# Graph layer: the dense node stage inside the edge loop, partition halves by parity of the node, TensorE adds x in the output stage

## The edit

The dense stage moves into the edge loop. An iteration now has UN = 8 groups; from iteration LAG = 3 on it also takes one chunk of 64 node pairs through the dense arithmetic, and the last two of 49 chunks follow the loop. Partition half s holds the nodes of parity s. The results use spare columns of the PSUM banks of the MLP. src and sh come in half iterations' pieces, and the gathers read the indices from the loaded tile. The layout of x in device memory follows the parity. `passes` counts one pass more where a window would be late for its chunk. In the output stage TensorE adds x to two of four components by matmuls with a diagonal matrix, GpSimd adds it to the other two, and ScalarE's scaling moves to VectorE.

```diff
+            def step(i, pp):                      # TensorE; p = i * 4 + pp, g = 2 * p
+                layers_ahead(p + 1, ring, 0)
+                radial(p, pp % 2, 0)
+                layer_wait(p + 1, ring, 1)
+                if dense and pp == 1:
+                    linear(i - LAG)               # 8 matmuls 64x64, 64 columns
+                layer(p + 1, ring, 1)
                 if not first(g):
+                    folding(g - 2, 0)
+                    segment_sum(g - 1, 2 * pp - 1 if pp else UN - 1)
+                layer_wait(p + 1, ring, 2)
+                if dense and pp == 3:
+                    outputs(i - LAG)              # 16 matmuls 64x64, 64 columns
+                    pe.wait_ge(o_ready, i - LAG + 1)
+                    pe.sem_inc(tile_gate, 1)
+                layer(p + 1, ring, 2)
+                radial(p, pp % 2, 1)
                 if not first(g):
+                    folding(g - 1, 1)
+                segment_sum(g, 2 * pp)
```

```diff
             def step(i, pp):                      # ScalarE
-                restage(...)                      # copy of idx, twice a pair
+                hidden(p + 1, ring, 0)
+                if dense and pp == 1:
+                    act.wait_ge(mlp_product, p * 3 + 5)
+                    copy_a(i - LAG)
+                hidden(p + 1, ring, 1)
+                if not first(g):
+                    move(g - 1, 1)
+                if dense and pp == 1:
+                    polynomials(i - LAG)          # square, two lines
+                if dense and pp == 3:
+                    act.wait_ge(mlp_product, p * 3 + 6)
+                    copy_o(i - LAG)
+                hidden(p + 1, ring, 2)
+                move(g, 0)
+                if dense and pp == 0:
+                    copy_sums(i - LAG, i * UN)
+                if dense and pp == 3:
+                    measure_o1(i - LAG)
```

```diff
             def gather(i, b):                     # GpSimd
                 pool.wait_ge(prod_ready, g - U + 1)
-                pool.wait_ge(idx_staged, i * U + b + 1)
+                pool.wait_ge(idx_loaded[h], i * 16)
             def iteration(i):                     # VectorE
                 for b in range(UN):
                     step(i, b)
+                    if b == 4:
+                        poly_start(i - LAG)
+                        poly_middle(i - LAG)
+                        poly_end(i - LAG)
+                    if b == 7:
+                        measure_o0(i - LAG)
-    dense_phase(nc, wts, wc0, wc1, x_all, o_all, sums, acc, sem)
```

```diff
             # output stage, TensorE, each of 25 tiles
-            for k in range(COMP):
-                last = nc.tensor.transpose(vector[:, k - 1] if k else y_ps[:, b, :, 0:C], y[:, b, k, :], ident[:, :])
+            for k in range(POOL_COMPS, COMP):
+                nc.tensor.matmul(vector[:, k - 1], o_of(g, k), diag[:, :], start=True, stop=False)
+                nc.tensor.matmul(vector[:, k - 1], x_of(g, k), ident[:, :], start=False, stop=True)
+            pe.wait_ge(y_made, g + 1)
+            for k in range(POOL_COMPS):
+                last = nc.tensor.transpose(vector[:, k - 1] if k else y_ps[:, b, :, 0:C], y[:, b, k, :], ident[:, :])
```

More of the change, by code:

```diff
@@ L364, in edge_phase @@
     quarters = sb("quarters", [P, 2, F])
+    x_t = sb("x_t", [P, 2, COMP, NC])
+    sums = sb("sums", [P, 2, 2 * NC])
+    a = sb("a", [P, COMP, NC])
+    sq = sb("sq", [P, COMP, NC])
+    line = sb("line", [P, 2, NC])
+    vv = sb("vv", [P, NC])
+    q = sb("q", [P, 2, NC])
+    basis = sb("basis", [P, COMP, NC])
+    junk = sb("junk", [P, 3, NC])
     mlp_ps = ctx.enter_context(nc.psum_tensor("mlp_ps", [P, 2, 512], f32))
@@ L390, in edge_phase @@
     added = sem("added")
[L391 to L397, removed]
+    sums_copied = sem("sums_copied")
+    a_ready = sem("a_ready")
+    a_copied = sem("a_copied")
+    squares = sem("squares")
+    lines = sem("lines")
+    poly = sem("poly")
+    b_ready = sem("b_ready")
+    o_ready = sem("o_ready")
+    o_copied = sem("o_copied")
+    o_measured = sem("o_measured")
+    per_pass = [*rbf_loaded, *idx_loaded, *sh_loaded, x_loaded, x_last_loaded, gather_gate, tile_gate, mlp_product,
+                mlp_active, radial_ready, columns_made, onehot_made, shot_made, prod_ready, summed, moved, folded, added,
+                sums_copied, a_ready, a_copied, squares, lines, poly, b_ready, o_ready, o_copied, o_measured]
+    n_passes = nc.values_load(passes[0:1, 0:1], min_val=1, max_val=N // W + 2)
+    with nc.Fori(0, n_passes):
         with nc.Block() as block:
@@ L415, in _, with load_rbf @@
-                for k in range(COMP):
[L416 to L420, removed]
+                def load_rbf(p, ring):
+                    if not first(p, 4):
+                        sp.wait_ge(mlp_product, p * 3 - 5)
+                    sp.dma_start(rbf_t[:, ring, :], rbf[bass.ds(p, 1), :, :].rearrange("a r c -> r (a c)"))\
+                      .then_inc(rbf_loaded[ring], 16)
@@ new lines, in iteration @@
+                def iteration(i):
+                    for pp in range(UN // 2):
+                        load_rbf(i * (UN // 2) + pp + 2, pp % 2)
+                        if pp == 0 and not first(i, LAG):
+                            load_x(i - LAG)
+                        if pp == 1 and not first(i):
+                            load_edges(i, 1)
+                        if pp == UN // 4 + 1:
+                            if isinstance(i, int) and i == ITERATIONS - 1:
+                                load_edges(i + 1, 0, LAST_TILES)
+                            else:
+                                load_edges(i + 1, 0)
@@ L422, in _ @@
+                for i in range(LAG):
+                    iteration(i)
+                with sp.Fori(LAG, ITERATIONS - 1) as i:
+                    iteration(i)
+                iteration(ITERATIONS - 1)
+                sp.dma_start(x_t[:, 1], x_sets[:, :, (CHUNKS - 1) * NC:CHUNKS * NC]).then_inc(x_last_loaded, 16)
+                load_x(CHUNKS - 2)
+                sp.wait_ge(x_loaded, 16 * (CHUNKS - 1))
             @block.scalar
             def _(act):
-                def stage(i, b):
-                    nc.scalar.copy(idx[:, b, :], src_all[:, bass.ds((i * U + b) * G, G)]).then_inc(idx_staged, 1)
@@ L428, in restage, with hidden @@
[L428 to L435, removed]
+                def hidden(p, ring, layer):
+                    act.wait_ge(mlp_product, p * 3 + layer + 1)
+                    o = hid[:, layer] if layer < 2 else r3[:, ring]
@@ L466, in _, with copy_sums @@
-                for b in range(U):
-                    stage(0, b)
+                    nc.scalar.activation(quarters[:, ring, :], sum_ps[:, 0:F], ACT.Identity).then_inc(moved, 1)
+                def copy_sums(j, complete):
+                    act.wait_ge(added, complete)
+                    if not first(j):
+                        act.wait_ge(a_ready, j)
+                    nc.scalar.activation(sums[:, :, :].rearrange("p h (s n) -> p h s n", s=2),
+                                         acc[:, :, bass.ds(j * (2 * NC), 2 * NC)].rearrange("p h (n s) -> p h s n", s=2),
+                                         ACT.Identity)\
+                      .then_inc(sums_copied, 1)
@@ new lines, in copy_a, with polynomials @@
+                def copy_a(j, last=False):
+                    act.wait_ge(a_ready, j + 1)
+                    if not first(j):
+                        act.wait_ge(b_ready, j)
+                    nc.scalar.activation(a[:, :, :].rearrange("p (h m) n -> p m h n", m=2), linear_ps(last), ACT.Identity)\
+                      .then_inc(a_copied, 1)
+                def polynomials(j):
+                    act.wait_ge(a_copied, j + 1)
+                    nc.scalar.activation(sq[:, :, :], a[:, :, :], ACT.Square).then_inc(squares, 1)
+                    for n, wc in enumerate((wc0, wc1)):
+                        last = nc.scalar.activation(line[:, n, :], a[:, 0, :], ACT.Identity,
+                                                    bias=wc[:, 0:1], scale=wc[:, 1:2])
+                    last.then_inc(lines, 1)
@@ new lines, in copy_o, with measure_o1 @@
+                def copy_o(j, last=False):
+                    act.wait_ge(o_ready, j + 1)
+                    nc.scalar.activation(
+                        o_all[:, :, bass.ds(j * NC, NC)].rearrange("p (h m) n -> p m h n", m=2),
+                        output_ps(last), ACT.Identity).then_inc(o_copied, 1)
+                def measure_o1(j):
+                    act.wait_ge(o_copied, j + 1)
+                    nc.scalar.activation(junk[:, :, :], o_all[:, 1:COMP, bass.ds(j * NC, NC)], ACT.Square,
+                                         accum_out=o1_squares[:, bass.ds(j, 1)]).then_inc(o_measured, 1)
@@ L468, in _ @@
                 for layer in range(3):
                     hidden(0, 0, layer)
[L470 to L476, removed]
+                for i in range(LAG):
+                    for pp in range(UN // 2):
```

(224 more changed lines are left out.)

649 lines of the change are left out of this document (270 added, 379 removed).

## The program it belongs to

```python
up0, up1 = h0 @ W_up0, einsum('ncx,cd->ndx', h1, W_up1)
r = silu(edge_rbf @ M1); r = silu(r @ M2); r = silu(r @ M3)
tpw = (r @ M4).reshape(-1, 4, C)
x0, x1 = up0[snd], up1[snd]                       # gathered by edge
m0e = tpw[:,0]*x0*sh0 + tpw[:,3]*einsum('ecx,ex->ec', x1, sh1)*inv3
m1e = tpw[:,1]*x0*sh1 + tpw[:,2]*x1*sh0
msg0, msg1 = segment_sum(m0e, rcv), segment_sum(m1e, rcv)
# dense part, by node
A0, A1 = msg0 @ W_lin0, msg1 @ W_lin1
vv = sum(A1*A1)
B0 = Wc0[0]*A0 + Wc0[1]*A0**2 + Wc0[2]*vv + Wc0[3]*A0**3 + Wc0[4]*A0*vv
B1 = (Wc1[0] + Wc1[1]*A0 + Wc1[2]*A0**2 + Wc1[3]*vv) * A1
o0, o1 = B0 @ WB0 + h0 @ Wsc0, B1 @ WB1 + h1 @ Wsc1
n0 = batch-normalised o0 (mean, variance over nodes) * gamma0 + beta0
n1 = o1 * rsqrt(mean(|o1|^2)/3 + eps) * gamma1
x = layernorm(x + concat(n0, n1))
```

## Baseline

| what | value |
|---|---|
| median of 3 runs | 3180.39 us |
| profiled execution: its time, its span | 3177.82 us, 3175.8 us |
| busy PE, PEld | 2275.5 us, 1515.6 us |
| busy DVE, ACT, POOL | 1530.2 us, 639.9 us, 1560.4 us |
| mean granted TensorE clock | 0.785 of full speed |
| DMA | 256.41 MB, 81 GB/s mean |

### Its profile

The page is one execution under the profiler, slowest core; times in us unless marked ns, Lnnn a source line. Parts: engine busy times, 40 slices in busy tenths (PEclk is TensorE's granted clock), DMA queues, the critical chain, the costliest instruction groups (busy, mean ns, idle before and its releaser), DMA issues. The chain is left out here.

```text
span 3175.8 us, 69563 instructions
## 1 busy us (share of the span) xinstructions
PE 2275.5 (72%) x25025; PEld 1515.6 (48%) x25025; DVE 1530.2 (48%) x2769; ACT 639.9 (20%) x1659; POOL 1560.4 (49%) x1688
## 2 busy tenths in 40 slices
PE   5776777766767767777677677776777777777786
PEld 4444444444444544444444444444444444544464
DVE  3444444444444444444444444444444444444466
ACT  2111111111111111111111111111111111111147
POOL 5555555555555455555555555555555555555501
PEclk7777887788888787878877778777777777777796
DMA  7222222322222223222222322222223222222202
GB/s 270 76 74 77 76 74 76 97 74 76 75 76 76 73 77 96 75 74 77 75 76 74 98 77 73 77 75 77 74 74 97 75 74 76 76 74 75 76 8 81
DMA packets 118831, 256.41 MB, mean 81 GB/s; under 512 B 31394, under 2 KB 63740, under 8 KB 118172
## 3 DMA queue, kind: packets, MB, share of 16 engines
q0 software_dynamic: 78496, 211.81, 23.1%
q1 hardware_dynamic: 38732, 34.48, 3.3%
q10 hardware_dynamic: 1584, 9.86, 0.8%
HBM read 243.08 MB, written 12.95 MB: 81 GB/s over the span
## 5 line engine op out<-in xcount | busy, mean ns | idle before, releaser
L482 POOL DMA_INDIRECT xg<-up_table,idx x1612 | 1527.0, 947 | 1470.6 <-ACT idx L426 1063.3
L612 PE MATMUL mlp_ps<-hid,wts 64*64 64x256 f32 x3232 | 402.9, 569 | 665.7 <-ACT hid L436 653.9
L559 DVE TENSOR_TENSOR acc<-shared_ps,acc 128x64 f32 x403 | 90.6, 225 | 1488.4 <-PE shared_ps L661 1462.3
L647 PE MATMUL sum_ps<-prod,shot 128*32 128x128 f32 (+1 forms) x12896 | 737.2, 388 | 1.9 <-DVE prod L546 1.0
L628 PE MATMUL radial_ps<-m,r 64*128 64x256 f32 x3224 | 617.3, 448 | 17.2 <-issue 12.4
L647 PEld LDWEIGHTS sum_ps<-prod,shot 128*32 128x32 f32 x12896 | 555.2, 138 | 63.6 <-issue 2.9
L444 ACT ACTIVATE quarters<-sum_ps 128x256 f32<-128x256 f32 x403 | 154.8, 384 | 1979.4 <-remote 1926.0
L612 PEld LDWEIGHTS mlp_ps<-hid,wts 64*64 64x64 f32 x3232 | 119.9, 180 | 821.7 <-issue 821.6
L628 PEld LDWEIGHTS radial_ps<-m,r 64*128 64x128 f32 x3224 | 348.3, 210 | 273.1 <-issue 252.8
L661 PEld LDWEIGHTS shared_ps<-fold,quarters 128*128 128x128 f32 x1612 | 291.0, 255 | 376.6 <-issue 372.0
L661 PE MATMUL shared_ps<-fold,quarters 128*128 128x32 f32 x1612 | 339.3, 342 | 159.2 <-ACT quarters L444 142.6
(11 more groups left out here) (108 smaller groups left out, 574.2 us busy)
## 6 DMA issues: line engine op xcount, KB each, us to landing
xg<-up_table,idx POOLq DMA_INDIRECT x1612
rbf_t<-in_rbf SPq DMA_DIRECT2D x200, 64.0 KB
xin<-in_x_pairs SPq DMA_DIRECT2D x10, 640.0 KB, 8.7
up_table<-up_out ACTq DMA_DIRECT2D x10, 640.0 KB, 7.7
x_all<-in_x_sets SPq DMA_DIRECT2D x4, 1600.0 KB
out<-res SPq DMA_DIRECT2D x48, 128.0 KB, 1.7
sh_all<-in_sh ACTq DMA_DIRECT2D x1, 3232.0 KB
dst_i<-in_dst SPq DMA_DIRECT2D x1, 808.0 KB, 6.3
```

What stands on the lines that cost most here:

```text
L482: nc.gpsimd.indirect_dma_start(out=xg[:, b, t, :], out_offset=None, in_=up_table[:, :], in_offset=bass.IndirectOffsetOnAxis(ap=idx[:, b, t ...
L612: last = nc.tensor.matmul(mlp_ps[halves[b], a, 0:SETCOLS], wts[halves[a], M2D + n - 1, halves[a]], hid[halves[a], n - 1, b, :], start=True ...
L647: last = nc.tensor.matmul(o, shot[:, b, tile, harmonic, :], terms, start=(tile, harmonic, quarter) in STARTS, stop=(tile, harmonic, quarte ...
```

## Timing with the edit

Slower: a run takes 11.0% more time than it did.

The changed kernel takes 3532.86 us (median of 9 runs, 3501.91 to 3547.12) where the kernel before takes 3180.66 us on the same chip: ratio 1.1099, 95% interval 1.107 to 1.1129, 11% slower. The profiled execution is a long one, 3554.97 us, with a span of 3553.1 us.

What follows compares the result with a forecast made beforehand. It took the PE-ScalarE-PE order and gathers waiting for idx copies to bound the edge loop, with no engine full. Sum: 3180 - 94 + 10 + 28 - 20 = 3104 us; forecast 3100 us, range 2900 to 3200 us.

Steps and rivals of the forecast that it cites:

- Earlier gathers may shorten the period: that is upside: Edge loop: gathers no longer preceded by an idx copy may shorten a pair's period; 20 us credited.
- the two things that bound a pair's 14.8 us: Edge loop: the order PE, ScalarE, PE through MLP, sums and fold; and four 1.25 us gathers starting after an idx copy.
- The reading of the late starts: Edge loop: ScalarE starts on a sum over 4 us after its matmuls began, so PE may really be full.
- The dense work in the loop: 47 of 50 iterations: added PE work mostly absorbed by 3.7 us idle before L612; 0.6 us an iteration charged, 28 us.
- The dense stage and the output stage outside the loop: Outside the loop: dense stage, squares pass, ScalarE's scaling removed, sh loaded in pieces, 94 us off; last two chunks about 10 back.
- The strongest way to the other side: Edge loop: PE full, 24 matmuls cost about 3 us an iteration, 141 us, gathers give nothing; near 3237 us; slower 0.27.

## Afterwards

### Why the prediction was wrong

The main cause of the measured outcome: the change took away ScalarE's idx copy, and with it the wait that kept the gathers in step with TensorE. GpSimd then issues them in bursts of up to eight and eleven, and while indirect DMAs are issued, TensorE's results come late (medians of 3.6 to 4.5 us for results that met four gathers, of 9 to 11 us for those that met eight; 0.03 us without gathers). With the wait put back alone, the changed kernel went from 1.110 to 1.026 of the kernel before (3313.4 against 3229.6 us); with the wait taken out of the kernel before alone, that one went to 1.131 (3674.0 us). What was not separated: whether it is the length of a burst that costs, or where in TensorE's order it falls, and how much of the loss comes through the granted clock, which fell from 0.785 to 0.738 of full speed with the change and stood at 0.760 with the wait put back.

- **"Earlier gathers may shorten the period: that is upside", 20 us.** This is the step that failed, by sign and by size: it costs some 270 us. The prediction also counted the gathers' late start among the two things that bound a pair's 14.8 us; eight gathers of 1.25 us are 10 us of it, and starting them earlier made the pair longer. I took the wait of GpSimd for ScalarE's copy, 37.5 us in 100, for a cost, because an engine was idle. It was idle time that GpSimd could afford (four gathers of 1.25 us in 7.4 us), and what it did for the kernel was to place the gathers.
- **The reading of the late starts.** I saw that ScalarE copied a sum over 4 us after its matmuls had begun and that this was put down to "remote" (an event that comes from no recorded instruction), and used it only to argue that TensorE might be full. The rows at the loop's end would have told more: the last gather is issued at 3020.9 us, and from there on the same copies mostly start 1.35 to 2.4 us after their matmuls begin. Two lines of the kernel before, a sum's matmuls and their copy:

```profile
3030.70 1.30 PE L647 MATMUL sum_ps<-prod,shot 128*32 128x256 f32 x32
...
3032.05 0.38 ACT L444 ACTIVATE quarters<-sum_ps 128x256 f32<-128x256 f32 x1 [2.25 <-PE sum_ps L647]
```

Without any gathers the loop takes 4.34 us a group instead of 8.47. A wait that goes away when another engine stops points to that engine.
- **The dense work in the loop: 28 us, to be hidden in TensorE's idle time.** It was mis-sized: 47 chunks cost 3.6 us each, 168 us, as the changed kernel with GpSimd's wait put back shows with and without the dense work (3313.4 and 3155.2 us; the loops 3168 and 3000 us). The idle time shown before the MLP's second layer, 3.7 us a pair, was not free room: in the kernel before the first layer's results that met four gathers came 4.5 us (median) behind the shown ends, so the gap is time in which TensorE's work was not yet done or not yet reported. Matmuls put into it are slowed as well: with the wait put back, the 16 output matmuls of one chunk, with gathers among them, started over more than 8 us (1499.75 to 1508); without gathers they started within 1 us.
- **The dense stage and the output stage outside the loop: 94 us off, 10 us back.** Right in kind, and near in size: the time outside the loop fell from 217.9 to 148.8 us, 69 us.
- **The strongest way to the other side, 3237 us.** It held a full TensorE, and so came near the loss of the kernel with the wait put back (3 us a chunk were assumed, 3.6 measured), but it set the gathers' effect to nothing, and the measured time lies 296 us above it.

The sum, on the profiled executions: loop +446, outside -69, span +377 us. On medians it is 352 us. The parts come near it and do not close: the bunched gathers, by the ratios with and without the wait, about 0.084 x 3180 = 268 us, the dense chunks 168 us, less 69 us, make 367 us, from runs on three chips.

### What to carry to other kernels

A wait that looks like waste can be what paces two engines that disturb each other: before it is removed, ask what the freed engine will do with its time, and beside whom. Where indirect DMAs run beside a TensorE chain, spread them into the stretches in which nobody waits for TensorE, and keep a semaphore that holds them there (how far this can be driven was not tried); smaller rows won nothing here, while the loop without gathers took half the time (1745 against 3404 us). Idle time of TensorE that is measured up to a modelled end is room for more work only if the engine that waits for the result starts at that end.

### What the runs showed of the hardware

- TensorE's completions lag their modelled ends while GpSimd issues indirect DMAs: median 0.04 us for those that met none, 2.0 to 2.6 us with two, 3.6 to 4.5 with four, 6 to 8 with six, 9 to 11 with eight. A longer lag meets more gathers by itself; that the gathers cause it is shown by the kernel without them, where the mean lag of a segment sum is 0.03 us instead of 2.5. ScalarE's and VectorE's instructions kept their lengths (a hidden layer 595 to 597 ns, a product 946 to 948 ns, with gathers and without).
- It does not hang on the bytes (rows of 64 bytes in place of 1 KB: 8.5 us a group at 11 GB/s) nor on GpSimd being busy (a multiplication in place of each gather: 4.6 us a group).
- Starts of small matmuls show it too. From the timeline of the changed kernel with the wait put back, matmuls of the output step with gathers between them (the profile has two records for each of these matmuls, so 16 are 32):

```profile
1500.53 0.28 PE L891 MATMUL mlp_ps<-basis,wts 64*64 64x64 f32 x2 [0.40 <-issue]
...
1501.98 0.35 PE L888 MATMUL mlp_ps<-x_t,wts 64*64 64x64 f32 x4 [0.50 <-issue]
...
1503.43 0.46 PE L891 MATMUL mlp_ps<-basis,wts 64*64 64x64 f32 x3 [1.10 <-issue]
...
1506.29 0.49 PE L891 MATMUL mlp_ps<-basis,wts 64*64 64x64 f32 x4 [0.94 <-issue]
```

and from the kernel without gathers, the whole step within 1032.29 to 1033.44:

```profile
1032.29 0.33 PE L882 MATMUL mlp_ps<-x_t,wts 64*64 64x64 f32 x4
...
1033.16 0.28 PE L885 MATMUL mlp_ps<-basis,wts 64*64 64x64 f32 x4
```

- The granted clock follows: 0.738 of full speed in the changed kernel, 0.971 without gathers, where TensorE is busy for 89% of the span instead of 69%. The same 27013 matmul records take 1681 us of TensorE's busy time there instead of 2437, so part of the time between the two goes with this clock; how much was not separated.
- The Trainium skill, SBUF — State Buffer, "SBUF: two separate sides", says that DMAs and compute operations do not slow each other and that TensorE never waits on anyone at its port. The runs here disagree with the first in effect: taking the indirect DMAs out shortens the loop from 3404 to 1745 us, with as many matmuls (and, as said, at a higher granted clock). Whether SBUF is where they meet, no run here shows.
